# Transformer stage: key copies on ScalarE, half of the value copy on GpSimd, value padding moved ahead on VectorE

## Chip, cores, metric

One Trainium2 chip, one core of it, one launch. The metric is the device time of the launch in microseconds (us), the median of several runs; lower is better. All numbers are fp32 unless the text says otherwise.

## What is computed

Eight sequences of 512 tokens, 128 wide, pass four blocks, each added to its input after a layer norm: softmax attention with a chunked linear pre-stage, a mixture-of-experts block, a six-layer Transformer with causal linear attention, and the same mixture-of-experts block again. The change is in the third block only, which is, per layer:

```python
q, k, v = (proj(W[l], b[l]) for W, b in ((Wq, bq), (Wk, bk), (Wv, bv)))   # 16 heads of 8
Qp, Kp = favor_phi(q, omega[l]), favor_phi(k, omega[l])                   # 16 features a head
# causal linear attention: scores masked to the lower triangle, times V, plus Q times the state so far
num = scores @ V + Qp @ kv_before
den = scores.sum(-1) + Qp @ ksum_before
a = (num / (den + 1e-6)) @ Wo[l] + bo[l]
h1 = layer_norm(out + a, g1[l], be1[l])
y = relu(h1 @ W1[l] + bf1[l]) @ W2[l] + bf2[l]
out = layer_norm(h1 + y, g2[l], be2[l])
```

## The kernel before

`transformer_block` works on one sequence (four tiles of 128 tokens) of one layer at a time, 48 of them, and overlaps three neighbours: in one **slot** it does the first part of a sequence ("in": turn, project, values, maps, keys, sums, scores), the attention of one ("mix": A0, A1, nums) and the last part of another ("out": att, Wo, h1, F1, F2). Every engine has its own program, a list of steps per slot in an order written out by hand (`TransformerPlan`): `SLOT` for TensorE and GpSimd, `ACT` for ScalarE, `DVE` for VectorE. Engines wait for each other through semaphores that count how often a PSUM bank was filled (`filled`) and emptied (`emptied`), and through named events (`s[...]`). `LEAD` and `FIRST` are the two opening slots, `TAIL` and `END` the two closing ones. Layer 0 also does the layer norm of the input (`first_part`, `second_part` on VectorE and `power` on GpSimd), and the first slot of each layer also copies staged weights (`weights_out`).

The steps the text needs, TensorE's order first:

- `turn` (L1081) transposes the four token tiles of a sequence into PSUM bank w0. Before it, ScalarE copies the tokens from `o` to `o_now` (L1251); after it ScalarE copies w0 to `oT` (L1254). `project` (L1097) needs `oT`.
- `values` (L1102) fills bank n1. VectorE adds the bias and writes `v_tok` twice (L1383): plane 1 on all 128 partitions, then plane 0 on the lower 64. `v_tok` has nine columns a head, the ninth is 1.
- `Wo` (L1185) fills n0. VectorE adds the residual `o_bias` (L1462), takes the layer norm's statistics (L1358 to L1364), GpSimd computes the power -0.5 (`t_rstd`, L979), VectorE normalises (`t_xn`, L1371), and TensorE transposes that in `h1` (L1192). GpSimd's order is `o_bias` (L975), power, `scaled` (L987), `h1b` (L991); after F2 it is power, `scaled`, `o`.
- `keys` (L1122) turns the key features into w0 and w1; VectorE copies them to `k_tok` (L1392). `F1` (L1198) needs the scaled h1 that ScalarE writes (L1290); its outputs are read by VectorE (L1473, three quarters) and ScalarE (L1295).
- `sums` (L1137) multiplies `k_tok` and `v_tok`; VectorE makes running sums (L1398, L1403) and spreads them by head to `kv` (L1410), then copies `v_tok` to the padded layout `v_pad` in four pieces (L1425).
- `S0` and `S1` (L1045) are the scores of the two halves of the heads; VectorE masks them (`mixed`, L1434). `S0` needs `qz`, four exponentials of ScalarE (L1277).
- `F2` (L1206), `nums` (L1167, transposes), then `A0` (L1065 and L1069), which needs `v_pad`, `kv` and all four `mixed` of `S0`; then `S1`, and the next slot's `turn`, `att` (L1176).

Of the kernel before, what the change touches and what calls it, by code (L numbers as in the profile page):

```python
# [11 lines left out]
ALU = mybir.AluOpType  # L12
ACT = mybir.ActivationFunctionType
AX = mybir.AxisListType
P = 128
TILES = 4
# [765 lines left out]
class TransformerPlan:  # L782
# [6 lines left out]
    END = "att Wo h1 F1 F2".split()  # L789
    ACT = "turn att project mapq A1 mapk h1 qz weights F1 A0".split()  # L790
    DVE = "values Wo Wo_norm keys weights F1 sums S0 F2 nums F2_norm S1".split()
# [12 lines left out]
def transformer_block(nc, mem, ins, B):  # L804
# [17 lines left out]
    with ExitStack() as ctx:  # L822
        def sb(name, shape, dt=F32):
            return ctx.enter_context(nc.sbuf_tensor("t_" + name, shape, dt))

        def sem(name):
# [20 lines left out]

        o_now = sb("o_now", [P, TILES, P])
        oT = sb("oT", [P, SEQ])
# [27 lines left out]
                for span in range(2)] for g in range(2)]  # L877
# [4 lines left out]

        EVENTS = dict(o_now=1, o_bias=1, k_sums=3, kv=4, v_tok=1, v_pad=1, den=2, inv=2,
                      stats=8, mv=8, eps=2, rstd=2, xn=8, scaled=2, h1b=1, o_new=1)
        PHASE = {n: "in" if n in ("o_now", "k_sums", "kv", "v_tok", "v_pad") else "mix" if n in ("den", "inv") else "out"
                 for n in EVENTS}
# [12 lines left out]
        with nc.Block() as block:  # L899
# [45 lines left out]
            def _(pool):  # L945
# [18 lines left out]
                def power(g):  # L964
                    pool.wait_ge(first_eps, g + 1)
                    nc.gpsimd.tensor_tensor(first["rstd"][:], first["var_eps"][:], mem["minus_half"][:, 0:TILES],
                                            ALU.pow).then_inc(first_rstd, 1)

                def body(step, slot, sequence):
                    if step == "S1" and slot.of("in") + 3 < B:  # L970
                        power(slot.of("in") + 3)
                    if step == "Wo":

                        tokens = sequence_of(mem["o"], sequence["out"]).rearrange("p (c d) -> p c d", c=TILES)
                        nc.gpsimd.tensor_tensor(o_bias[:], tokens, row(0), ALU.add).then_inc(s["o_bias"], 1)  # L975
                    if step in ("Wo", "F2"):
                        k = ("Wo", "F2").index(step)
                        wait(pool, "eps", slot, k + 1)
                        nc.gpsimd.tensor_tensor(m["rstd"][:], m["var_eps"][:],  # L979
                                                mem["minus_half"][:, 0:TILES], ALU.pow).then_inc(s["rstd"], 1)  # L980
                        wait(pool, "xn", slot, TILES * (k + 1))
                        pool.nop(nofuse=True)
# [15 lines left out]

                begin(pool, "o_bias rstd scaled h1b o_new")
                flat = v_tok[:].rearrange("p c s h d -> p c s (h d)")  # L1000
# [20 lines left out]
            def _(pe):  # L1021
# [53 lines left out]
                def body(step, slot, sequence):  # L1075
# [6 lines left out]
                    if step == "turn":  # L1082

                        wait(pe, "o_now", slot, 1)
                        free("w0")
                        for c in range(TILES):
                            t = nc.tensor.transpose(ps["w0"][:, chunk(c)], o_now[:, c, :], mem["ident"][:])
                        t.then_inc(filled["w0"], 1)
# [37 lines left out]
                    elif step == "sums":  # L1126

                        wait(pe, "v_tok", slot, 1)
                        for bank in ("w0", "w1"):
# [83 lines left out]
            def _(act):  # L1213
# [26 lines left out]
                def body(step, slot, sequence):  # L1240
# [3 lines left out]
                    if step == "turn":  # L1244

                        if slot.of("in") < B:
                            act.wait_ge(normed, slot.of("in") + 1)
                        else:
                            act.wait_ge(s["o_new"], slot.of("in") + 2)
                        act.nop(nofuse=True)  # L1250
                        nc.scalar.copy(o_now[:].rearrange("p c d -> p (c d)"),  # L1251
                                       sequence_of(mem["o"], sequence["in"])).then_inc(s["o_now"], 1)
                        full("w0")
# [46 lines left out]
                begin(act, "o_now")  # L1300
                pipeline(act, plan, weights_in, weights_out, body, plan.ACT)

            @block.vector
            def _(dve):
# [70 lines left out]
                def body(step, slot, sequence):  # L1375
# [3 lines left out]
                    if step == "values":  # L1379
                        wait(dve, "v_pad", slot, 0)  # L1380
                        full("n1")
                        for span, size in ((1, P), (0, SPAN)):
                            t = nc.vector.tensor_tensor(  # L1383
                                v_tok[0:size, :, span, :, 0:D],
                                ps["n1"][0:size, :].rearrange("p (c h d) -> p c h d", c=TILES, h=H),
                                bv[0:size, :].rearrange("p (h d) -> p h d", h=H).unsqueeze(1)
                                .broadcast_to([size, TILES, H, D]), ALU.add)
                            t.then_inc(*((s["v_tok"], 1) if span else (emptied["n1"], 1)))
                    elif step == "keys":
                        for half, bank in enumerate(("w0", "w1")):  # L1390
                            full(bank)
                            nc.vector.tensor_copy(k_tok[:].rearrange("p t c (s n) -> p (t c) s n", s=2, n=SPAN)[:, :, half, :],  # L1392
                                                  ps[bank][:].rearrange("p (c n) -> p c n", n=SPAN)
                                                  ).then_inc(emptied[bank], 1)
                    elif step == "sums":
# [12 lines left out]
                        for t_ in range(2):  # L1408
                            for i in range(2):
# [6 lines left out]
                                    .unsqueeze(1).broadcast_to([P, SPANS - 1, 2, 2, V]), ALU.mult).then_inc(s["kv"], 1)  # L1416

                        if "A1" in slot.steps:
                            wait_filled(dve, "n1", slot, "A1")
                            dve.nop(nofuse=True)  # L1420
                        wait(dve, "v_tok", slot, 1)
                        for g in range(2):
                            for span in range(2):
                                rows_ = slice(SPAN * span, SPAN * (span + 1))
                                t = nc.vector.tensor_copy(  # L1425
                                    own[g][span][:, :, :, 0:D],
                                    v_tok[rows_, :, 1, :, 0:D].rearrange("p c (k q) d -> p c k q d", q=2)
                                    [:, :, :, g ^ span, :])
                        t.then_inc(s["v_pad"], 1)
                    elif step[0] == "S":  # L1430
# [55 lines left out]

                begin(dve, "k_sums kv stats mv eps xn den inv v_tok v_pad")
                pipeline(dve, plan, weights_in, weights_out, body, plan.DVE)


# [606 lines left out]
```

## Time and profile before

| | |
|---|---|
| median of 3 runs | 3473.89 us (3473.78 to 3474.83) |
| the profiled execution, its own time | 3485.26 us |
| its span in the trace | 3483.5 us |
| mean granted TensorE clock | 0.97 of full speed |
| Transformer stage in the trace | about 1738 to 3144 us |
| busy share over the whole span | TensorE 90%, VectorE 71%, ScalarE 56%, GpSimd 36% |

Times in the trace are from the span's start. A row's count can cover several instructions that stand close together, and an fp32 matmul appears as two. "PE" is TensorE, "DVE" VectorE, "ACT" ScalarE, "POOL" GpSimd. "issue" is idle time for which the trace shows no other engine.

### The profile page before, as it was taken

What the parts mean: (1) busy time and instruction counts of PE and PEld (TensorE: products, weight loads), DVE (VectorE), ACT (ScalarE), POOL (GpSimd) and SP (SyncE); (2) the same over time, 40 slices, a digit from 0 to 9 for tenths busy, and PEclk for the clock granted to TensorE, in tenths of its full rate; (3) what the DMA queues carried; (4) which work ended last, traced back from release to release, by engine and by line L of the source; (5) the groups of instructions that cost most, each with busy time, mean ns of one, the idle gap of its engine ahead of it and who ended that gap; (6) DMA issues with size and microseconds to landing.
All of it is one profiled execution on the core that took longest, in us unless ns stands there. A gap on an engine that the chain in (4) does not pass through costs nothing. (4 is left out here: it accounts for less than half of the span.)

```text
span 3483.5 us, 125301 instructions
## 1 busy us (share of the span) xinstructions
PE 3130.5 (90%) x53104; PEld 2331.0 (67%) x53104; DVE 2483.1 (71%) x6325; ACT 1942.2 (56%) x4014; POOL 1261.4 (36%) x988
## 2 busy tenths in 40 slices
PE   3999999999999999799968989999998999976999
PEld 2777777777777776577745666666666666645777
DVE  3766667776777776677657877777777777756776
ACT  2666666666666665566544545555455555425665
POOL 3333333333333333355513233332333233334555
PEclk9999999999999999899989999999999999988999
DMA  2100001000000000233200000000000000002333
GB/s 93 34 28 31 31 27 34 30 31 27 32 31 33 27 28 25 80 110 112 95 27 3 3 18 3 13 8 3 18 3 3 18 3 3 3 2 78 116 118 104
DMA packets 75973, 129.36 MB, mean 37 GB/s; under 512 B 11424, under 2 KB 21152, under 8 KB 75040
## 3 DMA queue, kind: packets, MB, share of 16 engines
q1 hardware_dynamic: 75424, 121.36, 10.7%
q8 instruction: 428, 7.01, 0.9%
q14 instruction: 121, 0.99, 0.1%
HBM read 85.15 MB, written 2.62 MB: 25 GB/s over the span
## 5 line engine op out<-in xcount | busy, mean ns | idle before, releaser
L673 ACT ACTIVATE a_prob<-a_s,a_shift,a_scale 128x128 f32<-128x128 f32 (+3 forms) x512 | 311.8, 613 | 242.8 <-DVE a_shift L759 232.5
L1799 POOL TENSOR_TENSOR ffn_weighed<-ffn_silu,ffn_shares 128x512 f32<-128x512 f32 x256 | 332.3, 1301 | 265.1 <-ACT ffn_silu L1763 245.7
L756 DVE TENSOR_REDUCE a_neg_max<-a_s 128x2 f32<-128x256 f32 (+3 forms) x256 | 209.1, 817 | 295.7 <-PE a_s L575 295.7
L401 POOL TENSOR_TENSOR a_k_sin<-a_k_swap,sin_swap 128x512 f32<-128x512 f32 x64 | 83.2, 1300 | 780.5 <-DMA a_k_swap<-a_k_own 780.5
L979 POOL TENSOR_TENSOR t_rstd<-t_var_eps,minus_half 128x4 f32<-128x4 f32 x96 | 97.7, 1017 | 730.8 <-DVE t_var_eps L1364 730.8
L1284 ACT COPY t_num<-t_n 128x512 f32<-128x512 f32 x96 | 56.2, 585 | 454.6 <-PE t_n L1069 454.1
L1915 DVE TENSOR_TENSOR ffn_ps_u<-ffn_weighed,ffn_ps_u 128x512 f32<-128x512 f32 x256 | 177.6, 694 | 153.8 <-POOL ffn_weighed L1799 152.6
L1434 DVE TENSOR_TENSOR t_mixed<-t_s,upto 128x512 f32<-128x512 f32 x384 | 238.3, 684 | 11.1 <-PE t_s L1045 9.6
L1763 ACT ACTIVATE ffn_silu<-ffn_ps_g 128x512 f32<-128x512 f32 x272 | 163.1, 600 | 128.4 <-PE ffn_ps_g L1653 112.2
L661 ACT COPY a_probT<-a_t 128x128 f32<-128x128 f32 (+3 forms) x512 | 194.1, 434 | 65.6 <-PE a_t L590 62.7
L1748 ACT CAST ffn_h_hi<-ffn_ps_u 128x512 fp32r<-128x512 f32 x272 | 159.3, 586 | 122.6 <-DVE ffn_ps_u L1915 118.0
L1069 PE MATMUL t_n<-t_mixed,t_v_pad 128*32 128x64 f32 x6144 | 186.3, 223 | 40.2 <-DVE t_mixed L1434 33.7
L1069 PEld LDWEIGHTS t_n<-t_mixed,t_v_pad 128*32 128x32 f32 x6144 | 154.7, 111 | 82.8 <-issue 82.7
L571 PE MATMUL a_s<-a_keys,a_query 64*128 64x128 f32 (+3 forms) x1024 | 206.4, 480 | 3.3 <-ACT a_prob L673 3.3
L604 PE MATMUL a_z<-a_probT,a_tok 128*64 128x128 f32 x2560 | 189.3, 287 | 2.9 <-ACT a_probT L661 2.9
L1891 DVE TENSOR_TENSOR ffn_h_lo<-ffn_ps_u,ffn_h_hi 128x512 fp32r<-128x512 f32 x272 | 186.1, 684 | 0.5 <-ACT ffn_h_hi L1748 0.5
L1206 PE MATMUL t_w<-t_w,t_hid 128*128 128x128 f32 x1536 | 184.2, 278 | 2.1 <-DVE t_hid L1473 2.1
L1206 PEld LDWEIGHTS t_w<-t_w,t_hid 128*128 128x128 f32 x1536 | 175.1, 192 | 11.8 <-issue 11.8
L987 POOL TENSOR_TENSOR t_scaled<-t_xn,t_rows 128x512 f32<-128x512 f32 x96 | 122.1, 1272 | 155.4 <-DVE t_xn L1371 155.4
L1065 PE MATMUL t_n<-t_phi_q,t_kv 128*32 128x64 f32 x5376 | 161.9, 221 | 0.0
L604 PEld LDWEIGHTS a_z<-a_probT,a_tok 128*64 128x64 f32 x2560 | 141.3, 140 | 26.0 <-issue 17.1
L1045 PE MATMUL t_s<-t_qz,t_phi_k 32*64 32x128 f32 x6144 | 125.1, 281 | 33.6 <-issue 33.4
(230 smaller groups left out, 8910.9 us busy)
## 6 DMA issues: line engine op xcount, KB each, us to landing
ffn_shares<-ffn_spread SPq DMA_DIRECT2D x256, 256.0 KB, 3.1
a_k_swap<-a_k_own SPq DMA_DIRECT2D x128, 128.0 KB, 2.1
a_y_swap<-a_y_own SPq DMA_DIRECT2D x128, 128.0 KB, 2.0
a_staged<-in_pairs SPq DMA_DIRECT2D x8, 384.0 KB, 3.3
t_next<-in_t_w SPq DMA_DIRECT2D x12, 256.0 KB
t_next_rows<-in_t_rows SPq DMA_DIRECT2D x6, 448.0 KB
x<-in_x SPq DMA_DIRECT2D x8, 256.0 KB, 4.7
out<-x SPq DMA_DIRECT2D x8, 256.0 KB, 3.7
```

Source lines behind the costliest of these rows:

```text
L571: nc.tensor.matmul(ps[f"s{h}"][:, 0:(c + 1) * P], query[slot.parity][rows(1 - h), own], keys[slot.parity][rows(1 - h), 0:(c + 1) * P], sta ...
L604: t = nc.tensor.matmul(ps["z"][rows(h), c * P:(c + 1) * P], values[:, j, P + h * HD:P + (h + 1) * HD], probT[c % 2][:, h, j * P:(j + 1) * ...
L661: nc.scalar.copy(probT[c % 2][:, :, 0:(c + 1) * P] .rearrange("p h (j s n) -> p h j s n", s=2, n=HD)[:, :, :, half, :], ps[f"t{half}"][:, ...
L673: nc.scalar.activation(prob[c % 2][h][:, 0:(c + 1) * P], ps[f"s{h}"][:, 0:(c + 1) * P], ACT.Exp, bias=shift[:, k:k + 1], scale=scale[slot. ...
L756: nc.vector.tensor_reduce(neg_max[:, two], ps_s[:, :, 0:(c + 1) * P], AX.X, ALU.max, negate=True).then_inc(s["negs"], 1)
L1069: mm = nc.tensor.matmul(ps[bank][strip(r), at], v_pad[:, u, 4 * t + r, :, :].rearrange("p h n -> p (h n)"), mixed[t][r // 2 * 2 + u % 2][: ...
L1206: t = nc.tensor.matmul(ps["w1"][:, chunk(c)], hid[f][:, chunk(c)], w_2[:, f, :], start=f == 0, stop=f == FT - 1)
L1434: nc.vector.tensor_tensor(mixed[t_][r][:], ps[f"s{r}"][:].rearrange("p (u h n) -> p u h n", u=TILES, h=2), mem["upto"][:].unsqueeze(1).uns ...
L1763: nc.scalar.activation(silu[n % 2][:], ps_g[n % 2][:], ACT.Silu).then_inc(silu_done, 1)
L1799: nc.gpsimd.tensor_tensor(weighed[n % 2][:], silu[n % 2][:], shares[k % RING][:], ALU.mult).then_inc(weighed_done, 1)
L1891: nc.vector.tensor_tensor(h_lo[n % 3][:], ps_u[n % 3][:], h_hi[n % 3][:].bitcast(F32), ALU.subtract).then_inc(lo_done, 1)
L1915: nc.vector.tensor_tensor(ps_u[n % 3][:], (weighed if i else silu)[n % 2][:], ps_u[n % 3][:], ALU.mult).then_inc(hid_done, 1)
```

## The change

- **Turn.** `o_now` and its copy on ScalarE are gone; TensorE transposes straight from `o`, waiting for the event that ScalarE waited for.
- **Values.** VectorE writes only plane 1 of `v_tok`, in one instruction. Plane 0 (64 partitions, 4 x 16 x 8 numbers in each) is copied out of plane 1 by GpSimd (`own_values`). In ordinary slots this stands behind the power of the layer norm after Wo, ahead of GpSimd's wait for `t_xn`. TensorE's `sums` waits for it.
- **Keys.** The two copies of w0 and w1 to `k_tok` move from VectorE to ScalarE, between the scaled h1 and `qz`.
- **Padding.** The four copies to `v_pad` move on VectorE from behind `kv` (in `sums`) to the place where the key copies stood.

```diff
-    ACT = "turn att project mapq A1 mapk h1 qz weights F1 A0".split()
+    ACT = "turn att project mapq A1 mapk h1 keys qz weights F1 A0".split()
...
+                def own_values(slot):
+                    pool.wait_ge(emptied["n1"], slot.fill("n1", "values") + 2)
+                    pool.nop(nofuse=True)
+                    nc.gpsimd.tensor_copy(v_tok[0:SPAN, :, 0, :, 0:D],
+                                          v_tok[0:SPAN, :, 1, :, 0:D]).then_inc(s["v_own"], 1)
...
+                    if step == "values" and "Wo" not in slot.steps:
+                        own_values(slot)
...
                         nc.gpsimd.tensor_tensor(m["rstd"][:], m["var_eps"][:],
                                                 mem["minus_half"][:, 0:TILES], ALU.pow).then_inc(s["rstd"], 1)
+                        if step == "Wo" and "values" in slot.steps:
+                            own_values(slot)
                         wait(pool, "xn", slot, TILES * (k + 1))
...
-                        wait(pe, "o_now", slot, 1)
+                        if slot.of("in") < B:
+                            pe.wait_ge(normed, slot.of("in") + 1)
+                        else:
+                            pe.wait_ge(s["o_new"], slot.of("in") + 2)
                         free("w0")
...
-                        wait(pe, "v_tok", slot, 1)
+                        ready("n1", "values")
+                        wait(pe, "v_own", slot, 1)
...
-                        nc.scalar.copy(o_now[:].rearrange("p c d -> p (c d)"),
-                                       sequence_of(mem["o"], sequence["in"])).then_inc(s["o_now"], 1)
...
+                    elif step == "keys":
+                        for half, bank in enumerate(("w0", "w1")):
+                            full(bank)
+                            nc.scalar.copy(k_tok[:].rearrange("p t c (s n) -> p (t c) s n", s=2, n=SPAN)[:, :, half, :],
+                                           ps[bank][:].rearrange("p (c n) -> p c n", n=SPAN)
+                                           ).then_inc(emptied[bank], 1)
...
-                        for span, size in ((1, P), (0, SPAN)):
-                            t = nc.vector.tensor_tensor(
-                                v_tok[0:size, :, span, :, 0:D],
...
+                        nc.vector.tensor_tensor(
+                            v_tok[:, :, 1, :, 0:D], ps["n1"][:].rearrange("p (c h d) -> p c h d", c=TILES, h=H),
```

On VectorE, before, from the residual after Wo to the first masked scores of the slot (`t_k_tok` are the keys, `t_hid` the outputs of F1):

```order
L1371 TENSOR_SCALAR t_xn<-t_o_bias,t_mean_var,t_rstd 128x128 x4
L1392 COPY t_k_tok<-t_w 128x8x64 x2
L1473 TENSOR_SCALAR t_hid<-t_s,t_cols_v 128x512 x2
L1473 TENSOR_SCALAR t_hid<-t_w,t_cols_v 128x512
L1398 COPY t_k_sum<-t_w 128x2x36
L1403 TENSOR_TENSOR t_k_sum<-t_w,t_k_sum 128x2x36 x2
L1403 TENSOR_TENSOR t_k_sum<-t_w,t_k_sum 128x2x18
L1410 TENSOR_TENSOR t_kv<-t_k_sum,own_head 128x7x4x9 x4
L1425 COPY t_v_pad<-t_v_tok 64x4x8x8 x4
L1434 TENSOR_TENSOR t_mixed_0<-t_s,upto 128x512
```

The same place of the changed kernel on VectorE, whose line numbers are its own:

```order
L1383 TENSOR_SCALAR t_xn<-t_o_bias,t_mean_var,t_rstd 128x128 x4
L1407 COPY t_v_pad<-t_v_tok 64x4x8x8 x4
L1477 TENSOR_SCALAR t_hid<-t_s,t_cols_v 128x512 x2
L1477 TENSOR_SCALAR t_hid<-t_w,t_cols_v 128x512
L1415 COPY t_k_sum<-t_w 128x2x36
L1420 TENSOR_TENSOR t_k_sum<-t_w,t_k_sum 128x2x36 x2
L1420 TENSOR_TENSOR t_k_sum<-t_w,t_k_sum 128x2x18
L1427 TENSOR_TENSOR t_kv<-t_k_sum,own_head 128x7x4x9 x4
L1438 TENSOR_TENSOR t_mixed_0<-t_s,upto 128x512
```

The padding has left the place between `kv` and the masked scores, and stands where the key copies were.

On ScalarE, the changed kernel from the copy of A1's result to the start of the next slot:

```order
L1291 COPY t_num<-t_n 128x512
L1277 ACTIVATE t_phi_k<-t_s 128x512 x2
L1297 ACTIVATE t_oT<-t_n,t_cols 128x512
L1302 COPY t_k_tok<-t_w 128x8x64 x2
L1284 ACTIVATE t_qz<-t_s,strip_bias 128x8x64 x4
L1308 ACTIVATE t_hid<-t_n,t_cols 128x512
L1291 COPY t_num<-t_n 128x512
L1261 COPY t_oT<-t_w 128x512
```

The two key copies are new ahead of `qz`, and the row `COPY t_o_now<-o` that stood ahead of the last one is gone.

## Rows read from the trace of the kernel before

**Rows 1.** Busy time by stretch: PE, PEld, DVE, ACT, POOL, clock, DMA

```profile
1945.00:2912.00 967.00, 883.77 (x19165) 630.12 (x19161) 749.08 (x2168) 507.75 (x833) 299.02 (x253) 0.99 0.03 8
```

**Rows 2.** TensorE's groups in 1945 to 2912: busy, mean ns, idle before

```profile
L1069 PE MATMUL t_n<-t_mixed,t_v_pad 128*32 128x64 f32 x4517 | 133.8, 220 | 22.5 <-DVE t_mixed L1434 20.7 <-issue 1.8
...
L1045 PE MATMUL t_s<-t_qz,t_phi_k 32*64 32x128 f32 x4488 | 90.5, 278 | 25.6 <-issue 25.5
...
L1087 PE MATMUL t_w<-ident,t_o_now 128*128 128x128 f32 x140 | 23.4, 290 | 8.6 <-ACT t_o_now L1251 6.1 <-issue 1.1 <-DVE t_att L1454 0.4
```

**Rows 3.** TensorE in order of time, one slot: start, length

```profile
2216.93 1.20 PE L1045 MATMUL t_s<-t_qz,t_phi_k 32*64 32x128 f32 x64 [0.18 <-issue]
2218.06 3.84 PE L1206 MATMUL t_w<-t_w,t_hid 128*128 128x128 f32 x32
...
2223.13 0.32 PE L1069 MATMUL t_n<-t_mixed,t_v_pad 128*32 128x64 f32 x8 [0.59 <-DVE t_mixed L1434]
```

**Rows 4.** VectorE, the same slot

```profile
2209.19 1.11 DVE L1371 TENSOR_SCALAR t_xn<-t_o_bias,t_mean_var,t_rstd 128x128 f32<-128x128 f32 x4 [1.13 <-POOL t_rstd L979]
2212.05 1.29 DVE L1392 COPY t_k_tok<-t_w 128x512 f32<-128x512 f32 x2 [1.75 <-PE t_w L1122]
2213.52 1.61 DVE L1473 TENSOR_SCALAR t_hid<-t_s,t_cols_v 128x512 f32<-128x512 f32 x2 [0.18 <-PE t_s L1198]
2216.10 0.75 DVE L1473 TENSOR_SCALAR t_hid<-t_w,t_cols_v 128x512 f32<-128x512 f32 x1 [0.96 <-PE t_w L1198]
...
2219.17 1.19 DVE L1425 COPY t_v_pad<-t_v_tok 64x256 f32<-64x256 f32 x4
2220.39 2.48 DVE L1434 TENSOR_TENSOR t_mixed<-t_s,upto 128x512 f32<-128x512 f32 x4
2222.79 0.68 DVE L1481 TENSOR_TENSOR t_o_bias<-t_w,t_h1b 128x512 f32<-128x512 f32 x1
```

**Rows 5.** ScalarE, the same slot

```profile
2211.53 0.78 ACT L1290 ACTIVATE t_oT<-t_n,t_cols 128x512 f32<-128x512 f32 x1
2212.21 2.41 ACT L1277 ACTIVATE t_qz<-t_s,strip_bias 128x512 f32<-128x512 f32 x4
...
2225.07 0.58 ACT L1284 COPY t_num<-t_n 128x512 f32<-128x512 f32 x1 [9.14 <-PE t_n L1069]
```

**Rows 6.** GpSimd, the same slot, and TensorE's h1 in it

```profile
2208.14 1.02 POOL L979 TENSOR_TENSOR t_rstd<-t_var_eps,minus_half 128x4 f32<-128x4 f32 x1 [2.46 <-DVE t_var_eps L1364]
2210.45 1.28 POOL L987 TENSOR_TENSOR t_scaled<-t_xn,t_rows 128x512 f32<-128x512 f32 x1 [1.29 <-DVE t_xn L1371]
...
2210.71 0.60 PE L1192 MATMUL t_n<-ident,t_xn 128*128 128x128 f32 x4
```

**Rows 7.** The first slot of a layer, TensorE: turn and project

```profile
2256.65 0.66 PE L1087 MATMUL t_w<-ident,t_o_now 128*128 128x128 f32 x4 [1.43 <-ACT t_o_now L1251]
2257.98 1.98 PE L1097 MATMUL t_w<-t_oT,t_w_in 128*128 128x512 f32 x4 [0.24 <-ACT t_oT L1254]
```

**Rows 8.** Copies of VectorE and GpSimd in weights_out: ns min/median/max, start

```profile
L1350 DVE COPY t_w<-t_next x6: 412/1039/1040, 1809.2 to 2919.3; 128x512 f32<-128x512 f32 x6
...
L955 POOL COPY t_rows<-t_next_rows x6: 822/904/905, 1809.7 to 2919.1; 128x768 f32<-128x768 f32 x6
```

**Rows 9.** TensorE's h1 in a slot of layer 0, one of layer 5

```profile
1878.12 0.66 PE L1192 MATMUL t_n<-ident,t_xn 128*128 128x128 f32 x4 [1.88 <-DVE t_xn L1371]
...
2956.36 0.66 PE L1192 MATMUL t_n<-ident,t_xn 128*128 128x128 f32 x4 [0.91 <-DVE t_xn L1371]
```

**Rows 10.** The opening slot: TensorE's waits, sums and A0

```profile
1764.77 0.75 PE L1137 MATMUL t_w<-t_v_tok,t_k_tok 128*32 128x36 f32 x64 [1.58 <-DVE t_k_tok L1392]
...
1771.89 0.39 PE L1069 MATMUL t_n<-t_mixed,t_v_pad 128*32 128x64 f32 x5 [2.95 <-DVE t_mixed L1434]
```

**Rows 11.** A gap inside one run of S1's matmuls, and the instruction queue

```profile
2254.29 0.93 PE L1045 MATMUL t_s<-t_qz,t_phi_k 32*64 32x128 f32 x42 [1.35 <-issue]
...
q8 instruction: 428, 7.01, 0.9%
```

More of the change, by code:

```diff
@@ L846, in transformer_block @@
         next_cols, next_rows = sb("next_cols", [P, 4 + FT]), sb("next_rows", [P, 7 * P])
-        o_now = sb("o_now", [P, TILES, P])
         oT = sb("oT", [P, SEQ])
@@ L881, in transformer_block @@
         emptied = {k: sem("emptied_" + k) for k in plan.BANKS}
-        EVENTS = dict(o_now=1, o_bias=1, k_sums=3, kv=4, v_tok=1, v_pad=1, den=2, inv=2,
+        EVENTS = dict(o_bias=1, k_sums=3, kv=4, v_own=1, v_pad=1, den=2, inv=2,
                       stats=8, mv=8, eps=2, rstd=2, xn=8, scaled=2, h1b=1, o_new=1)
-        PHASE = {n: "in" if n in ("o_now", "k_sums", "kv", "v_tok", "v_pad") else "mix" if n in ("den", "inv") else "out"
+        PHASE = {n: "in" if n in ("k_sums", "kv", "v_own", "v_pad") else "mix" if n in ("den", "inv") else "out"
                  for n in EVENTS}
@@ L997, in body @@
                             nc.gpsimd.tensor_tensor(x4, x4, out, ALU.add).then_inc(s[name], 1)
-                begin(pool, "o_bias rstd scaled h1b o_new")
+                begin(pool, "o_bias rstd scaled h1b o_new v_own")
                 flat = v_tok[:].rearrange("p c s h d -> p c s (h d)")
@@ L1082, in body @@
                     if step == "turn":
-                        wait(pe, "o_now", slot, 1)
+                        if slot.of("in") < B:
+                            pe.wait_ge(normed, slot.of("in") + 1)
+                        else:
+                            pe.wait_ge(s["o_new"], slot.of("in") + 2)
                         free("w0")
+                        tokens = sequence_of(mem["o"], sequence["in"])
                         for c in range(TILES):
-                            t = nc.tensor.transpose(ps["w0"][:, chunk(c)], o_now[:, c, :], mem["ident"][:])
+                            t = nc.tensor.transpose(ps["w0"][:, chunk(c)], tokens[:, chunk(c)], mem["ident"][:])
                         t.then_inc(filled["w0"], 1)
@@ L1244, in body @@
                     if step == "turn":
[L1246 to L1250, printed above, removed]
-                        nc.scalar.copy(o_now[:].rearrange("p c d -> p (c d)"),
-                                       sequence_of(mem["o"], sequence["in"])).then_inc(s["o_now"], 1)
                         full("w0")
@@ L1299, in _ @@
                 act.sem_inc(made_out["act"], 1)
-                begin(act, "o_now")
                 pipeline(act, plan, weights_in, weights_out, body, plan.ACT)
@@ L1380, in body @@
                         wait(dve, "v_pad", slot, 0)
+                        wait(dve, "v_own", slot, 0)
                         full("n1")
-                        for span, size in ((1, P), (0, SPAN)):
-                            t = nc.vector.tensor_tensor(
-                                v_tok[0:size, :, span, :, 0:D],
[L1385 to L1388, printed above, removed]
-                    elif step == "keys":
[L1390 to L1394, printed above, removed]
+                        nc.vector.tensor_tensor(
+                            v_tok[:, :, 1, :, 0:D], ps["n1"][:].rearrange("p (c h d) -> p c h d", c=TILES, h=H),
+                            bv[:].rearrange("p (h d) -> p h d", h=H).unsqueeze(1).broadcast_to([P, TILES, H, D]),
+                            ALU.add).then_inc(emptied["n1"], 1)
+                    elif step == "keys":
+                        if "A1" in slot.steps:
+                            wait_filled(dve, "n1", slot, "A1")
+                            dve.nop(nofuse=True)
+                        wait_emptied(dve, "n1", slot, "values")
+                        for g in range(2):
+                            for span in range(2):
+                                rows_ = slice(SPAN * span, SPAN * (span + 1))
+                                t = nc.vector.tensor_copy(
+                                    own[g][span][:, :, :, 0:D],
+                                    v_tok[rows_, :, 1, :, 0:D].rearrange("p c (k q) d -> p c k q d", q=2)
+                                    [:, :, :, g ^ span, :])
+                        t.then_inc(s["v_pad"], 1)
                     elif step == "sums":
@@ L1416, in body @@
                                     .unsqueeze(1).broadcast_to([P, SPANS - 1, 2, 2, V]), ALU.mult).then_inc(s["kv"], 1)
[L1418 to L1429, printed above, removed]
                     elif step[0] == "S":
@@ L1485, in body @@
                         statistics(slot, 1)
-                begin(dve, "k_sums kv stats mv eps xn den inv v_tok v_pad")
+                begin(dve, "k_sums kv stats mv eps xn den inv v_pad")
                 pipeline(dve, plan, weights_in, weights_out, body, plan.DVE)
```

## The prediction

> **What bounds the kernel now.** I read the busy time by stretch first, then TensorE's groups, then one slot engine by engine. In the long middle of the Transformer stage TensorE is busy 883.8 of 967 us, 91%, and VectorE 749 us, 77% [rows 1]. So TensorE sets the time, and a saving elsewhere counts only where TensorE waits for it. Its waits there [rows 2]: A0 waits 20.7 us for the masked scores, 36 times about 0.58; the scores have 25.5 us of "issue"; the turn waits 6.1 us for `o_now`, in four places only. One slot shows how the first comes about: F2 ends at 2218.06 + 3.84 = 2221.90, nums follow, and A0 starts at 2223.13 after 0.59 idle [rows 3], because VectorE does the padding (2219.17, 1.19 us) before the masks (2220.39, 2.48 us, to 2222.87) [rows 4]. A slot lasts 967/36 = 26.9 us on average.
>
> A second chain runs close behind: VectorE's residual after F2, GpSimd's power, `scaled`, `o` and `o_bias`, VectorE's residual after Wo, power, `t_xn`, and TensorE's h1. In the ordinary slot `t_xn` ends at 2209.19 + 1.11 = 2210.30 [rows 4] and h1 starts at 2210.71 [rows 6]: 0.41 us of slack. In layer 0 and in layer 5 the chain is already the longer one; h1 waits 1.88 and 0.91 us [rows 9].
>
> **Padding moved.** Behind `kv` it costs the chain 1.22 us (2220.39 - 2219.17). In its new place VectorE was idle: between `t_xn`'s end at 2210.30 and F1's first output at 2213.52 lie 3.2 us, of which the key copies, now gone, took 1.29 [rows 4]. The padding's 1.19 fits. The masks then end at 2221.65, before nums end, and A0's whole 0.59 goes. VectorE's residual after F2 starts not at 2222.79 [rows 4] but when F2 is done, about 2222.04: the second chain gains 0.75.
>
> **Keys on ScalarE.** Not run there before; the nearest row is a PSUM to SBUF copy of 128x512, 0.58 [rows 5], and with a strided output of the same form `qz` takes 2.41/4 = 0.60 an instruction [rows 5]. So 1.2 us for two, bounds 1.1 and 1.4 (VectorE's time 1.29 and a little). They delay `qz` from 2212.21-2214.62 to an end near 2215.8 [rows 5]; S0 starts at 2216.93 [rows 3]. 1.1 us of cover is left, so it costs nothing in ordinary slots. If the cover went, each 0.1 us would cost 0.1 a slot. `sums`, ahead of S0, has its keys near 2213.5.
>
> **Half plane on GpSimd.** The lower bound of its length is the 768-column copy's 0.82 [rows 8] cut to 512 columns, 0.55; the upper is the two-input 128x512 operation, 1.28 [rows 6]. It is a copy, so I take 0.6. Its place is between the power and `scaled`, 1.29 us in which GpSimd waits for `t_xn` [rows 6]. But `t_xn` runs in just that gap, and VectorE's copies stretch beside a GpSimd copy: 412 ns alone, 1039 beside a copy of 0.82 [rows 8], so 0.63 more, 0.2 less than the copy lasts. `t_xn` at 343 ns for 128 columns I take to be of the same kind as that copy; then it ends d = 0.6 - 0.2 = 0.4 later (bounds 0 and 1.1).
>
> The Trainium skill ("SBUF — State Buffer", section on SBUF's two separate sides) says that VectorE in a two-port mode and GpSimd take a shared port pair as an exclusive lock for a whole instruction, and the loser blocks. By that rule alone d would be the full 0.6, the trace's copies say 0.4; and with 0.6 h1 would be late by 0.03 in an ordinary slot.
>
> Slack at h1 in an ordinary slot is then 0.41 + 0.75 - 0.59 - 0.4 = 0.17 us: still TensorE's. The saved half on VectorE (1.28 for both, about 0.6) is worth nothing there, as VectorE then waits for GpSimd's `o_bias`. The padding in its new place runs beside `scaled` and `h1b`; stretched by both (2 x 1.28) it takes 3.7 us from `t_xn`'s end where 3.2 - 0.25 are free, but the third hidden output waits 0.96 for TensorE behind the first two [rows 4] and absorbs the 0.7.
>
> **Turn.** In ordinary slots `o_now` was ready as the scores ended: nothing. In the first slot of a layer the turn waits 1.43 [rows 7] because ScalarE copies weights first. Now it starts at once and `project` follows `oT`, 1.4 earlier. Five layers have it (layer 0's is bound by the layer norm's chain).
>
> **The sum.**
> - 36 ordinary A0 waits: -20.7 [rows 2].
> - Layer starts: 4 x 1.4 in that stretch and one behind it, less 0.1 each for VectorE's weight copies that Wo awaits: -6.5.
> - Slots bound by the second chain: 5 in layer 5 and 4 in layer 0, each 0.75 - 0.4 = 0.35: -3.2. The first of layer 5's slots is ordinary, -0.6, and the tail, without a half-plane copy, keeps 0.75: -1.3 together.
> - LEAD: the scores wait for `qz` behind the keys (+1.0), FIRST gains 1.2 by the padding out of a wait of the kind of [rows 10]: -0.2.
> - Instruction stream: gaps inside one run of matmuls, such as 1.35 us [rows 11], 17 of them in the middle stretch, are no engine's. TensorE's instructions come in 428 blocks [rows 11], about 4.4 a slot. Where a block arrives in nums or early A0, the 0.59 of waiting hid part of its arrival. I put that at 8 of the 36 slots and 0.4 each, a choice: +3.
>
> Together -20.7 - 6.5 - 3.2 - 1.3 - 0.2 + 3 = -28.9. The profiled execution took 3485.3 us, 11.4 above the median, so it should come to about 3456 and the median to **3445 us**. Alone, this case has 3437 to 3453.
>
> **Rivals.**
> - *GpSimd's copy is slow.* At 1.28 us d is 1.1; ordinary slots without a stall (19 of 36) lose 0.53 of their 0.59 to h1, the nine chain-bound slots change by +0.35 instead of -0.35. That gives back 10 + 6.3: 3461 us. For it: short runs of 8 columns with a stride, which no GpSimd copy of the trace has. Against: `t_rows`' rate.
> - *The instruction stream takes the gain.* If every earlier A0 only meets its block sooner in half the slots, 18 x 0.55 = 10 us are kept back rather than 3: 3452 us. For it: 25.5 us of such gaps already [rows 2]. Against: the 17 gaps lie in S1, after A0's wait, and their blocks were asked for after it as far as their place in the run tells.
> - *Slower: the half-plane copy sets the slot.* An ordinary slot changes by d - 0.75 - 0.41 once that is above -0.59: its gain is gone at d = 1.16, a copy of 1.4 us. The whole kernel breaks even near d = 1.6, where 19 x 0.4 and 9 x 0.85 of loss meet the 17 stalled slots (10), the layer starts (6.5) and the tail; a copy of 2.0 us passes 0.2% slower. At 2.5 us (d 2.3): 19 x 1.14 + 17 x 0.04 + 9 x 1.55 - 6.5 - 1.3 + 3 = +32: 3505 us. For it: GpSimd's power of 4 columns takes 1.02 [rows 6], so its costs need not follow the columns. Against: every plain operation of 512 columns is at or below 1.3.
> - *No change.* ScalarE's copies cost twice the row and `qz` reaches S0 late by what A0 gained: they would have to take 2.9 us together. Nothing in the trace does; the rest of the gains would still leave some -5: 3469.
>
> **Chances.** Forecast 0.60, slow copy at 1.28 0.14, stream 0.12, no change 0.06, slower 0.08. The range takes the first three with their edges: 3437 to 3462. A measurement of this kernel tells about 0.2%, 7 us, from no change. Faster: 0.60 + 0.14 + 0.12 + a little of the rest, 0.87; same 0.05; slower 0.08.
>
> **What the profile after would show.** A0's wait for `t_mixed` near zero, with the masks ending before nums; the residual after F2 waiting for TensorE; the half-plane copy near 0.6 us and `t_xn` about 0.4 longer beside it; h1 without a wait in the ordinary slot but still 1.5 and 0.5 in layers 0 and 5; `qz` ending about 1 us before S0; no o_now wait. The prediction is wrong if the half-plane copy is over 1 us, if h1 waits in every slot, or if "issue" in the scores grows by over 10 us.

## Result, and the profile after

| | before | after |
|---|---|---|
| median of the runs of this comparison | 3474.36 us (4 runs, 3473.78 to 3481.46) | 3442.11 us (4 runs, 3430.53 to 3443.95) |
| ratio, 95% interval | | 0.9891 (0.9874 to 0.9907) |
| the profiled execution / its span | 3485.26 / 3483.5 us | 3430.53 / 3428.8 us |

The change is faster by 1.1%. The ratio times the median of before is 3436.5 us: a gain of 38 us (32 to 44), where 29 were forecast, and half a microsecond outside the range at its fast end. The plain difference of the medians is 32, and 3442 by itself lies inside the range; two more comparisons, below, gave 41 and 42. Of the 54.7 us between the two spans, 8.0 lie ahead of the changed block, where the kernels are the same: the last transposes of the mixture-of-experts block start at 1736.26 before and at 1728.30 after, and over the 17 profiles of this text that start moves by 17 us. So the profiles are compared below by the stage alone.

About the stretch of [rows 1], columns as there:

```profile
1928.60:2862.40 933.80, 877.63 (x19233) 626.54 (x19235) 770.88 (x2064) 522.54 (x872) 318.98 (x288) 1.00 0.03 9
```

This window holds 4.0 us more of the program than [rows 1] does: it starts 12.96 us ahead of its first turn (1941.56), where [rows 1] starts 9.70 ahead of 1954.70, and ends 4.13 ahead of a turn (2866.53), not 4.82 (2916.82). From turn to turn, 35 slots, it is 962.12 us before and 924.97 after: 37.1 less, with TensorE busy for 878.4 and 869.3. Three quarters of what went are its waits. TensorE's groups in the window of the row (busy, mean ns, idle before), against [rows 2]:

```profile
L1078 PE MATMUL t_n<-t_mixed,t_v_pad 128*32 128x64 f32 x4488 | 133.3, 221 | 0.3 <-issue 0.2
L1054 PE MATMUL t_s<-t_qz,t_phi_k 32*64 32x128 f32 x4544 | 91.3, 278 | 25.8 <-issue 25.7
L1110 PE MATMUL t_w<-t_oT,t_w_in 128*128 128x512 f32 x140 | 69.0, 615 | 4.7 <-ACT t_oT L1261 4.7
L1199 PE MATMUL t_n<-t_w_o,t_attT 128*128 128x128 f32 x280 | 37.3, 276 | 2.1 <-issue 2.1
```

A0 waited 20.7 us for the masked scores and now none. The scores' gaps are what they were, 25.7 against 25.5: the instruction stream took nothing back. (Over 36 slots they come to 22.0 to 27.8 in the 17 profiles, so 3 us of them could not be told from chance.) New is 2.1 ahead of Wo.

One ordinary slot on TensorE (start, length; the runs of A0 between are left out), for [rows 3]:

```profile
2195.23 1.20 PE L1054 MATMUL t_s<-t_qz,t_phi_k 32*64 32x128 f32 x64 [0.18 <-issue]
2196.35 3.84 PE L1220 MATMUL t_w<-t_w,t_hid 128*128 128x128 f32 x32
...
2200.76 0.32 PE L1078 MATMUL t_n<-t_mixed,t_v_pad 128*32 128x64 f32 x8
...
2202.57 1.21 PE L1054 MATMUL t_s<-t_qz,t_phi_k 32*64 32x128 f32 x64
2203.71 0.66 PE L1100 MATMUL t_w<-ident,o 128*128 128x128 f32 x4
```

And before, the end of the slot of [rows 3]:

```profile
2224.94 1.21 PE L1045 MATMUL t_s<-t_qz,t_phi_k 32*64 32x128 f32 x64
2226.22 0.66 PE L1087 MATMUL t_w<-ident,t_o_now 128*128 128x128 f32 x4
```

Read starts, not waits. From F2 to A0 it was 2223.13 - 2218.06 = 5.07, now 2200.76 - 2196.35 = 4.41: 0.66 earlier, where the wait column had 0.59. From S1 to the turn it was 1.28 and is 1.14: the direct turn starts 0.14 sooner, though no wait for `o_now` was shown there. Turn to turn, a slot without a gap in its scores lasts 26.37 before and 25.57 to 25.61 after.

VectorE in that slot, for [rows 4], then GpSimd for [rows 6], then ScalarE for [rows 5]:

```profile
2187.40 1.38 DVE L1383 TENSOR_SCALAR t_xn<-t_o_bias,t_mean_var,t_rstd 128x128 f32<-128x128 f32 x4 [1.13 <-POOL t_rstd L986]
2188.70 3.36 DVE L1407 COPY t_v_pad<-t_v_tok 64x256 f32<-64x256 f32 x4
2192.09 1.41 DVE L1477 TENSOR_SCALAR t_hid<-t_s,t_cols_v 128x512 f32<-128x512 f32 x2
2194.39 0.75 DVE L1477 TENSOR_SCALAR t_hid<-t_w,t_cols_v 128x512 f32<-128x512 f32 x1 [0.89 <-PE t_w L1212]
...
2197.47 2.48 DVE L1438 TENSOR_TENSOR t_mixed<-t_s,upto 128x512 f32<-128x512 f32 x4
2200.33 0.69 DVE L1485 TENSOR_TENSOR t_o_bias<-t_w,t_h1b 128x512 f32<-128x512 f32 x1 [0.39 <-PE t_w L1220]
```

```profile
2187.32 0.61 POOL L971 COPY t_v_tok<-t_v_tok 64x512 f32<-64x512 f32 x1
2188.92 1.27 POOL L996 TENSOR_TENSOR t_scaled<-t_xn,t_rows 128x512 f32<-128x512 f32 x1 [1.00 <-DVE t_xn L1383]
2190.34 1.27 POOL L1000 TENSOR_TENSOR t_h1b<-t_scaled,t_be_bf 128x512 f32<-128x512 f32 x1
```

```profile
2190.50 1.06 ACT L1302 COPY t_k_tok<-t_w 128x512 f32<-128x512 f32 x2
2191.44 2.44 ACT L1284 ACTIVATE t_qz<-t_s,strip_bias 128x512 f32<-128x512 f32 x4
```

The half plane takes 0.61, `t_xn` beside it 1.38 in place of 1.11, the padding beside `scaled` and `h1b` 3.36 in place of 1.19, and the third F1 output absorbs that in its wait. `qz` ends at 2193.88, 1.35 ahead of S0. The residual after F2 waits for TensorE, 0.39.

The start of a layer, after (TensorE, then VectorE), against the same layer's in [rows 7]:

```profile
2230.65 0.66 PE L1100 MATMUL t_w<-ident,o 128*128 128x128 f32 x4
...
2232.06 1.98 PE L1110 MATMUL t_w<-t_oT,t_w_in 128*128 128x512 f32 x4 [0.31 <-ACT t_oT L1261]
...
2235.60 1.13 PE L1199 MATMUL t_n<-t_w_o,t_attT 128*128 128x128 f32 x8 [0.67 <-issue]
```

```profile
2234.26 1.04 DVE L1362 COPY t_w<-t_next 128x512 f32<-128x512 f32 x1
```

And the first Wo of that layer before:

```profile
2260.69 1.06 PE L1185 MATMUL t_n<-t_w_o,t_attT 128*128 128x128 f32 x8
```

The turn no longer waits, but `Wo` now does, until VectorE's weight copies end (2235.30). From the scores' end to Wo it was 1.43 of wait and 4.04 more (2256.65 to 2260.69); it is 4.95. Of the 1.4 us only 0.5 is gained. (`Wo` waits in the program for the event that the last of these copies sets.)

### The profile page after: what moved, and what is told of

Read it like the earlier page. It is cut to its first block and busy times, and to the rows that moved or that the text cites. A ratio compares the mean times of both kernels' runs of the same rounds, so it can differ in the third digit from the quotient of the medians.

```text
span 3428.8 us, 125252 instructions
## 1 busy us (share of the span) xinstructions
PE 3106.4 (91%) x53104; PEld 2315.4 (68%) x53104; DVE 2504.1 (73%) x6181; ACT 1961.1 (57%) x4062; POOL 1288.7 (38%) x1036
## 5 line engine op out<-in xcount | busy, mean ns | idle before, releaser
L1078 PEld LDWEIGHTS t_n<-t_mixed,t_v_pad 128*32 128x32 f32 x6144 | 143.2, 111 | 45.9 <-issue 42.8
L1407 DVE COPY t_v_pad<-t_v_tok 64x256 f32<-64x256 f32 x192 | 155.5, 810 | 5.5 <-PE t_n L1078 3.5
L1383 DVE TENSOR_SCALAR t_xn<-t_o_bias,t_mean_var,t_rstd 128x128 f32<-128x128 f32 x384 | 118.8, 371 | 55.6 <-POOL t_rstd L986 55.6
```

The source lines that it names most:

```text
L1078: mm = nc.tensor.matmul(ps[bank][strip(r), at], v_pad[:, u, 4 * t + r, :, :].rearrange("p h n -> p (h n)"), mixed[t][r // 2 * 2 + u % 2][: ...
```

## Experiments

"Stage" is the time from the second to the 48th turn of the profiled execution (before 1276.6, after 1231.6), "slot" the length of an ordinary one, "half clock" the time between 1900 and 3030 us at the lower of TensorE's two levels (1.2 GHz, granted 0.5); one stretch of 3.4 us of it, near 1900 us, is in most kernels' layer 0 and falls just inside this window in some and just ahead of it in others, after among them (1898.7). "Saved" is against before in the same comparison, whose medians were 3477.95, 3480.75, 3476.9 and 3480.94.

| | median, us (runs) | ratio (interval) | saved | stage | slot | half clock |
|---|---|---|---|---|---|---|
| before, profiled | | | | 1276.6 | 26.37 | 20.4 |
| after, profiled | | 0.9891 | | 1231.6 | 25.6 | 0 |
| 1 turn, layer starts only | 3468.29 (12) | 0.9971 (0.9958 to 0.9984) | 10 | 1266.3 | 26.4 | 0 |
| 1 turn everywhere | 3468.12 (12) | 0.9974 (0.9963 to 0.9985) | 10 | 1262.4 | 26.3 | 3.4 |
| 1 keys and padding | 3440.56 (4) | 0.9896 (0.9877 to 0.9916) | 37 | 1240.1 | 25.7 | 13.6 |
| 1 values | 3478.38 (12) | 1.0001 (0.9991 to 1.001) | 0 | 1273.3 | 26.4 | 17.0 |
| 2 the whole | 3440.09 (4) | 0.9890 (0.9874 to 0.9907) | 41 | 1229.5 | 25.6 | 3.4 |
| 2 all but values | 3438.18 (4) | 0.9886 (0.9870 to 0.9903) | 43 | 1227.6 | 25.6 | 0 |
| 2 all but turn | 3444.13 (4) | 0.9903 (0.9882 to 0.9925) | 37 | 1239.3 | 25.8 | 13.6 |
| 2 all but the first turns | 3445.41 (4) | 0.9898 (0.9881 to 0.9916) | 35 | 1235.5 | 25.6 | 17.0 |
| 3 keys only | 3475.71 (12) | 0.9994 (0.9981 to 1.0006) | 1 | 1271.4 | 26.4 | 17.0 |
| 3 padding only | 3445.46 (6) | 0.9909 (0.9889 to 0.9930) | 31 | 1238.9 | 25.7 | 13.6 |
| 3 half plane late | 3431.81 (5) | 0.9867 (0.9845 to 0.9889) | 45 | 1230.0 | 25.6 | 0 |
| 3 half plane twice | 3439.71 (6) | 0.9895 (0.9875 to 0.9915) | 37 | 1235.1 | 25.6 | 3.4 |
| 4 the whole | 3438.82 (6) | 0.9887 (0.9867 to 0.9907) | 42 | 1232.2 | 25.6 | 3.4 |
| 4 half plane late | 3428.87 (4) | 0.9853 (0.9829 to 0.9876) | 52 | 1229.7 | 25.6 | 3.4 |
| 4 all but values | 3434.42 (6) | 0.9869 (0.9846 to 0.9892) | 47 | 1228.0 | 25.6 | 0 |

### The parts alone

**Direct turn in the first slot of each layer only:**

```diff
+                        direct = slot.steps is plan.SLOT and slot.group % B == 1
+                        if not direct:
+                            wait(pe, "o_now", slot, 1)
```

> The kernel before, with the direct turn from `o` in the first slot of each layer alone (six slots); all other slots keep `o_now`. My sum: 1.4 us less in each of five layer starts, -6.5 us. Rival (clock): in the profile before, the granted clock stood at half for 3.4 to 6.8 us right behind four of these layer starts, where TensorE had idled in a gap of the scores and again in the wait for `o_now`; in the profile of the changed kernel it stood at half behind none of them. If the wait brings the clock down, this edit alone also takes those stretches away, 17 us at half worth about 8.5 us: -12 to -15 us, and the trace has no such stretch there.

**Direct turn in every slot** (the turn's part of the diff above, nothing else):

> The kernel before with the direct turn in all slots and nothing else. My sum (nothing in ordinary slots): the same as with the layer starts alone. Rival (the turn waits everywhere): the turn of an ordinary slot starts 1.28 us after the scores' first matmul before, 1.13 after the change, so 0.15 more in each of some 25 slots whose scores do not stall: 3 to 4 us beyond the layer starts alone.

The five layer starts give all of the 10 us, where 6.5 was my sum. The half-clock stretches behind them are gone, as the rival had it, and 10 lies between my sum and its 12 to 15. The other turns give 0.07 us each by the slot's length, below what the medians tell.

**Keys and padding:**

```diff
-    ACT = "turn att project mapq A1 mapk h1 qz weights F1 A0".split()
+    ACT = "turn att project mapq A1 mapk h1 keys qz weights F1 A0".split()
...
                     elif step == "keys":
+                        for g in range(2):
+                            for span in range(2):
```

> The kernel before with the key copies on ScalarE and the padding in their place, nothing else; both planes of the values stay on VectorE and `o_now` stays. My sum: A0's 36 waits -20.7, nine slots of layers 0 and 5 now gain the full 0.75 each as no half-plane copy stretches `t_xn`, -6.8, tail and opening -1.5, instruction stream +3: -26 us. If the stream gives nothing back: -29. If the clock is what I missed, the half-clock stretches at the layer starts are still there.

**Half plane on GpSimd:**

> The kernel before with the half plane of the values copied by GpSimd, nothing else. My reading: `t_xn` ends 0.27 us later (as in the profile after), hidden by 0.41 of slack in ordinary slots, and +0.27 in each of nine slots where h1 waits for it: +2.5 us. Rival (the VectorE time saved is worth something by itself): 0.6 us of VectorE in 48 slots would show as up to -10 us.

Keys and padding are nearly the whole of it, and more than either sum (26 and 29); the half plane is worth nothing by itself.

### The whole with one part left out

**The whole again:**

> The whole change once more, beside the runs that leave one part of it out. If its first comparison (0.989, some 37 us) holds, its median is 36 to 38 us below before. The theory by slots: an ordinary slot goes from 26.4 to 25.6 us, of which 0.66 is A0's earlier start and 0.1 the turn's. A rival: the first comparison was partly chance and it lands at the 29 us of the forecast.

**All but values** (VectorE writes both planes):

> Keys on ScalarE, padding moved and direct turn, but both planes of the values written by VectorE, so GpSimd has no copy. If the parts add up (keys with padding alone gave 36 us, the turn alone 9) it saves 45 us, 8 us more than the whole change, and the half plane on GpSimd costs those 8. If the half plane costs only the stretch of t_xn (0.27 us in each of 9 slots bound by the second chain) it is 2 to 3 us faster than the whole. If the parts overlap (the turn's gain is gone once keys and padding are moved) it equals the whole within 2 us.

**All but turn** (`o_now` in every slot):

> Everything but the turn: o_now and its copy on ScalarE are kept in every slot. If the turn is worth on top of the rest what it gave alone (9 us), this is 9 us slower than the whole change, a ratio of about 0.992 to before. If the parts overlap, it is level with keys and padding alone, 0.9896. By slots: an ordinary one at 25.7 rather than 25.6, and a wait of 1.4 us at each layer's first turn, so 36 x 0.1 + 5 x 1.4 = 10 us slower.

By the stage the parts add: keys with padding 36.5 and the turn 14.2 make 50.7, together 49.0 (1276.6 - 1227.6), and the half plane then costs 1.9. The medians, whose runs spread by 10 us, can't hold that.

**`o_now` kept in the first slot of each layer only:**

```diff
+                        direct = not (slot.steps is plan.SLOT and slot.group % B == 1)
```

> The whole change, but with o_now kept in the first slot of each layer alone (five slots); every other turn is direct. The first theory: only the wait itself comes back, 5 x 1.3 to 1.4, so 6 to 7 us slower than the whole change. The rival: behind such a wait the granted clock falls to its half level for 3.4 us, as the profile before shows behind several layer starts, and the profile after shows none; then half-clock stretches come back in this profile and it is 9 to 14 us slower.

Half-clock stretches are back, 17.0 us against 0 to 3.4, 10.2 of them at layer starts. By the medians it is 5 us slower than the whole, by the stage 3 to 6: nearer the first theory's 6 to 7 than the rival's 9 to 14. How a stretch looks: TensorE at a layer start of before, and of this kernel:

```profile
2038.31 0.66 PE L1087 MATMUL t_w<-ident,t_o_now 128*128 128x128 f32 x4 [1.76 <-ACT t_o_now L1251]
2038.80 0.60 PE L1176 MATMUL t_n<-ident,t_att 128*128 128x128 f32 x4
2039.64 3.63 PE L1097 MATMUL t_w<-t_oT,t_w_in 128*128 128x512 f32 x4 [0.24 <-ACT t_oT L1254]
```

```profile
2035.04 1.11 PE L1104 MATMUL t_w<-ident,t_o_now 128*128 128x128 f32 x4 [1.48 <-ACT t_o_now L1272]
...
2036.84 3.78 PE L1114 MATMUL t_w<-t_oT,t_w_in 128*128 128x512 f32 x4
```

Project takes 3.63 and 3.78 us for four matmuls that take 1.98 in [rows 7]. Before's first slots of two layers with the same work, the first with such a stretch and the second without (the column behind POOL is the clock):

```profile
2038.31:2065.86 27.55, 26.12 (x544) 18.29 (x545) 19.64 (x57) 14.27 (x23) 8.70 (x9) 0.94 0.16 50
2256.65:2283.02 26.37, 24.74 (x544) 17.71 (x545) 19.68 (x57) 14.28 (x23) 8.73 (x9) 1.00 0.16 53
```

Neither has a gap in its scores; the 1.18 us between them are the clock's. All profiles agree: the seven kernels' profiles in which the first turns wait for `o_now` have 13.6 to 20.4 us at half clock, the ten in which they don't 0 to 3.4. At the layer starts alone it is 10.2 to 17.1 us (22 of 35 starts) against none (0 of 50). The runs without a profile point the same way. Averaged over all runs of a kernel in a comparison, the mean granted clock is 0.974 to 0.9755 where the first turns wait and 0.976 to 0.9785 where they don't, but for the first four runs of after, 0.9752. Among those with the padding moved, the two slots around a layer start take, less the scores' gaps, 53.0 us on average where the clock stayed up (nine such starts), 54.2 with 3.4 us at half clock (nine), 52.0 where the first turn is direct (40). So a layer start's wait costs 1.0 by itself and 1.2 more for 3.4 us at half clock.

### One step further apart

**Keys only:**

> The key copies move to ScalarE and nothing else does: the padding stays behind kv, o_now stays, both planes are VectorE's. If the padding's place is the whole gain of keys and padding (36 us), this is within 3 us of before: VectorE's 1.29 us were idle time, so the masks end where they did and A0 keeps its 0.59 wait. The rival: VectorE's earlier hid and kv carry on to the masks and A0 starts earlier by some tenths, then 36 x 0.3 = 10 us faster.

Nothing moved, as expected. TensorE's group for A0 from 1930 to 2880 still waits for the masks:

```profile
L1069 PE MATMUL t_n<-t_mixed,t_v_pad 128*32 128x64 f32 x4416 | 130.7, 220 | 19.9 <-DVE t_mixed L1435 19.4 <-issue 0.5
```

**Padding only**, behind the key copies on VectorE:

```diff
                                                   ps[bank][:].rearrange("p (c n) -> p c n", n=SPAN)
                                                   ).then_inc(emptied[bank], 1)
+                        for g in range(2):
+                            for span in range(2):
```

> The padding moves to the place behind the key copies, which stay on VectorE; ScalarE gains nothing. First theory: padding stretched beside GpSimd's two operations no longer fits before F1's outputs (1.2 to 1.6 us for the keys, 3.4 for the padding where 3.2 are free), so the third F1 output and sums end some 1.3 us later, of which the third output's wait of 0.96 takes most; A0's wait still goes: 26 to 36 us faster. The rival: kv and the masks are late by the overhang of about 0.5, and half of the gain is gone, 15 to 20 us faster.

My fear was misplaced. On VectorE, in an ordinary slot:

```profile
2170.49 1.29 DVE L1393 COPY t_k_tok<-t_w 128x512 f32<-128x512 f32 x2 [2.17 <-PE t_w L1122]
2171.70 1.19 DVE L1403 COPY t_v_pad<-t_v_tok 64x256 f32<-64x256 f32 x4
...
2174.57 0.74 DVE L1473 TENSOR_SCALAR t_hid<-t_w,t_cols_v 128x512 f32<-128x512 f32 x1
```

Behind the keys the padding no longer lies beside GpSimd's operations and takes its 1.19. It fits without ScalarE's help: an ordinary slot is 25.73 as with the keys moved too, and the stage is 37.7 shorter than before's, where keys and padding together gave 36.5. The medians have 31 and 37, with intervals that overlap (24 to 39, 29 to 43).

**Half plane behind `h1b`:**

```diff
                         nc.gpsimd.tensor_tensor(m["rstd"][:], m["var_eps"][:],
                                                 mem["minus_half"][:, 0:TILES], ALU.pow).then_inc(s["rstd"], 1)
-                        if step == "Wo" and "values" in slot.steps:
-                            own_values(slot)
...
                         t.then_inc(*((added, 1) if last else (s[name], 1)))
+                        if step == "Wo" and "values" in slot.steps:
+                            own_values(slot)
```

> The whole change, but GpSimd's half plane stands behind h1b instead of behind the power, so t_xn should take 1.11 us again and not 1.38. First theory: that stretch of 0.27 counts in the slots bound by the layer norm's chain alone, 9 of them: 2.4 us faster than the whole change, a ratio of about 0.988. The rival: the copy now runs beside the end of the padding and delays sums, and it is no faster or 2 to 4 us slower than the whole.

**A second copy of the same size ahead of the half plane's**, an addition to the work:

```diff
+                    nc.gpsimd.tensor_copy(spare[:], v_tok[0:SPAN, :, 1, :, 0:D])
                     nc.gpsimd.tensor_copy(v_tok[0:SPAN, :, 0, :, 0:D],
```

> The whole change, with one more copy of the same size on GpSimd (into a spare buffer) ahead of the half plane's, so 1.2 us instead of 0.6 run beside t_xn. If t_xn is stretched in proportion (0.27 for each 0.6) it takes 1.65 us; an ordinary slot has 0.17 us of slack ahead of h1, so h1 waits 0.10 in 36 slots and 0.27 more in 9: 6 us slower than the whole change. The rival, one engine held out for the other's whole instruction: t_xn takes 2.0 us or more and it is 15 to 21 us slower.

VectorE and GpSimd in a slot with two copies:

```profile
2163.32 1.67 DVE L1385 TENSOR_SCALAR t_xn<-t_o_bias,t_mean_var,t_rstd 128x128 f32<-128x128 f32 x4 [1.13 <-POOL t_rstd L988]
```

```profile
2163.24 0.60 POOL L972 COPY t_spare<-t_v_tok 64x512 f32<-64x512 f32 x1
2163.79 0.61 POOL L973 COPY t_v_tok<-t_v_tok 64x512 f32<-64x512 f32 x1
```

And with the late half plane:

```profile
2164.30 1.11 DVE L1383 TENSOR_SCALAR t_xn<-t_o_bias,t_mean_var,t_rstd 128x128 f32<-128x128 f32 x4 [1.13 <-POOL t_rstd L986]
2165.33 3.68 DVE L1407 COPY t_v_pad<-t_v_tok 64x256 f32<-64x256 f32 x4
```

`t_xn` is 1.11, 1.38 and 1.67 with none, one and two copies beside it: 0.28 for each 0.6 us of copy. It is four instructions, and the rows by line (ns: shortest, median, longest) tell which of them was held, before and after:

```profile
L1371 DVE TENSOR_SCALAR t_xn<-t_o_bias,t_mean_var,t_rstd x4: 342/344/346, 2209.2 to 2210.0; 128x128 f32<-128x128 f32 x4
```

```profile
L1383 DVE TENSOR_SCALAR t_xn<-t_o_bias,t_mean_var,t_rstd x4: 334/334/611, 2187.4 to 2188.4; 128x128 f32<-128x128 f32 x4
```

The first one, from 2187.40, takes 0.61 and ends at 2188.01, 0.08 behind the copy (2187.93); the other three take their usual time. It is so in all 37 slots of after between 1900 and 2900 us (0.081 to 0.086 behind). With two copies it is the first two instructions, 0.61 and 0.63. In the padding above, the second and third of four pieces take 1.35 and 1.40 in place of 0.29 and end 0.15 behind `scaled` and `h1b`. So a VectorE instruction that meets GpSimd's is held until that one ends, and what it loses is that wait less its own work.

The two copies' stage is 3.5 us longer than after's and 5.6 and 2.9 longer than the two repeats', where 6 was expected; in the stage h1 waits over 0.1 us 17 times, for 15.2 us in all, in place of 9 times for 11.3 in the second comparison's whole.

### Whole, late half plane and none, together

> The whole change, a third time, now beside the variant with the late half plane. 36 to 38 us faster than before, as twice already. If the first comparisons were low by chance, up to 42.

> The whole change with GpSimd's half plane behind h1b. If only t_xn's stretch counts (0.27 us in the slots bound by the layer norm's chain): 2 to 3 us faster than the whole. If the half plane behind the power costs what the parts' sum lacks: 6 to 8 us faster than the whole.

> No half plane on GpSimd at all. It should be level with the late half plane within 2 us, 2 to 3 us faster than the whole under the first theory, 6 to 8 under the second.

By the medians the late half plane is the fastest version: 10 us ahead of the whole in the same comparison (ratio of the medians 0.9971), 45 and 52 ahead of before. Of that only some 1 us is seen in the stage (1230.0 and 1229.7 against 1229.5 to 1232.2). Its two profiled executions, 3435.56 and 3434.88, were the slowest of their comparisons, those of the whole (3430.53, 3429.42, 3434.32) the fastest, so the profiles can't show the difference that the other runs have. Part of it goes with the clock: the mean granted clock of the four runs of the late version is 0.9785, of the whole's six 0.9763. Why it was higher, and where the rest comes from, is open.

## Why the prediction was right or wrong

**The stretch of A0's wait: right in mechanism, too small.** The masks end before nums, A0's wait is gone, and the padding's place alone does it (31 us of the 37 of keys and padding by the medians, all of it by the stage). The term was 36 x 0.59 = 20.7; a slot became 0.64 shorter (26.37 to 25.73): 23.0. (The 967 us hold 36 such waits but 35 turns: a slot lasted 27.5 us, not the 26.9 of the prediction.) The wait column counts from the modelled end of the matmul ahead, and the next one can start before that end.

**The turn in ordinary slots, "nothing": wrong.** On top of the moved padding it shortens a slot from 25.73 to about 25.6, 0.13 each, some 5 us in 36 slots. No wait was shown, but the start came 0.14 late all the same.

**Layer starts, -6.5: too small, and made up of other things.** The direct turn at the layer starts alone saved 10. I let the whole 1.4 go and set 0.1 against it for VectorE's weight copies. Wo waits for these, 0.67 in the rows above, and the start is worth 0.5 in the rows above, 1.0 in the sum of two slots. What I left out, a term put at nothing, is the clock: at the layer starts before had 17 us at the half level, after none, and each 3.4 us of it costs 1.2: some 6 us in these two executions.

**The instruction stream, +3: it did not come.** The scores' gaps stayed (25.7).

**The chain-bound slots: near the forecast, though d was not.** d was 0.27, not 0.4. One reason stands in [rows 8]: the GpSimd copy beside VectorE's 1039 ns takes 904 there, not the 822 of the one without it, so VectorE lost 0.28 less than the copy lasted, and not 0.2. By that d a slot should gain 0.75 - 0.27 = 0.48. Three such slots of layer 5 (before from the turns at 2944.44, 2971.75 and 3026.50, after from 2892.82, 2919.99 and 2973.96) went, less the scores' gaps, from 27.13 to 26.83 on average: 0.30, where 0.35 was forecast. Without any half plane they take 26.43. What takes the rest of the 0.48 is open.

The Trainium skill ("SBUF — State Buffer", section on SBUF's two separate sides) has the two engines take a shared port pair as an exclusive lock for a whole instruction, and the loser blocks. The traces agree with that, as the ends of the held instructions show; what the prediction had wrong is its price by that rule, d = 0.6. The held instruction's own 0.34 of work did not come on top of the wait, so one copy cost 0.27 and two 0.56.

TensorE still waits in these slots, and longer than before. The prediction said 1.5 us in layer 0 and 0.5 in layer 5, down from 1.88 and 0.91; but what TensorE saves ahead of h1 (0.64) is above what the chain saves (0.30), and the 0.91 of layer 5 became 1.23:

```profile
1837.08 0.95 PE L1206 MATMUL t_n<-ident,t_xn 128*128 128x128 f32 x4 [2.75 <-DVE t_xn L1383]
...
2932.22 0.66 PE L1206 MATMUL t_n<-ident,t_xn 128*128 128x128 f32 x4 [1.23 <-DVE t_xn L1383]
```

**What held.** The half plane at 0.6; key copies on ScalarE 1.06 for 1.2, with `qz` still in time; the padding at 3.36 for 3.7, absorbed by the third F1 output. Slack at h1 in the slot above is 2189.00 - 2188.78 less the 0.05 that it takes from `t_xn`'s end where h1 waits: 0.17, the number forecast.

**The sum again,** with measured terms. The 36 slots from the turn at 1954.70 to the one at 2944.44 took 989.7 us, after (1941.56 to 2892.82) 951.3: 38.5 less. The terms give 36 x 0.64 + 36 x 0.13 + 5 x 0.74 (1.0 less two turns' 0.13) + 5 x 1.2 = 23.0 + 4.7 + 3.7 + 5.9 = 37.3; the prediction had 20.7 + 6.5 - 3 = 24.2 for the same stretch. The other slots of the stage, six ahead and four behind, gave 5.1 and 1.4 and make it the stage's 45.0; in layer 0 single slots differ by up to 1.3 us between the three profiles of this same kernel, so those 5.1 can't be told apart further.

Between medians the gain is 38 to 42. The two profiled executions lie at the ends of their spreads: after's had a mean granted clock of 0.978, its three others 0.974 to 0.975; before's had 0.972, where the 64 runs of before in the four comparisons average 0.975. Which stretches the others had at half clock is not recorded.

The failed step is thus the sum. It was too small by the clock behind the layer starts (some 6 us, put at nothing), the turn in ordinary slots (4.7, put at nothing) and A0's earlier start (2.3), it gave the layer starts' wait 2.8 too much, and it set 3 aside for an instruction stream that took nothing. The low end, 3437, allowed no term above its row. That the result lies only half a microsecond outside is no merit of these terms.

## What to carry to other kernels

When a wait on the busiest engine goes, count from start to start of its neighbours, not by the wait column, and test a removed copy on the path even where no wait is shown. When an engine is released early, ask which copy it meets next, here the weight copies ahead of Wo. A wait of 1.4 us on TensorE cost, in 22 of 35 cases, 1.2 or more on top of it, in the clock.

## What the runs showed of the hardware

- VectorE's `t_xn` (four of 128 columns) took 1.11 us alone, 1.38 beside one GpSimd copy of 0.6 and 1.67 beside two. The instruction that met the copy ended 0.08 us behind it, and its neighbours took their usual time.
- Four VectorE copies of 64x256 took 1.19 us behind GpSimd's two-input operations and 3.36 beside them, 3.68 with a further GpSimd copy of 0.68 at their end. Each piece that met a GpSimd instruction ended 0.15 us behind it.
- The granted clock fell to half during or just behind a 1.4 to 1.8 us wait of TensorE in 22 of 35 layer starts, some of one execution and not others (before: 2038.31 fell, 2256.65 did not), and at none of 50 without the wait. What decides it was not found.
